# Twelve of 117 score groups exponentiated by VectorE with a polynomial in a fused cross-attention and MoE kernel

### What is the reference?

```python
qkv = (x @ w_qkv.T).reshape(B, N, 3, H, D).transpose(2, 0, 3, 1, 4)
q, k, v = (qkv[0], qkv[1], qkv[2])
kv = context.reshape(B, N_c, 2, H, D).transpose(2, 0, 3, 1, 4)
k = jnp.concatenate([kv[0], k], axis=2)
v = jnp.concatenate([kv[1], v], axis=2)
attn = jnp.einsum('bhnd,bhmd->bhnm', q * scale, k).astype(jnp.float32)
attn = jax.nn.softmax(attn, axis=-1).astype(dtype)
out = jnp.einsum('bhnm,bhmd->bhnd', attn, v)
out = out.transpose(0, 2, 1, 3).reshape(B, N, C) @ w_proj.T + b_proj
# ... x + tanh(g_xattn) * out, then x + tanh(g_ffn) * moe(layernorm(x))
```

### What does the change do?

In each unit, 12 groups (POLY_AT) skip ScalarE. VectorE reads their scores from PSUM, scales them to an fp32 bit pattern held as int32, splits exponent and fraction with bit operations, and evaluates a cubic in Horner form: seven operations of 128 x 1,024 elements per group. The constant factor of the polynomial goes into the values: GpSimd scales the value rows of those groups once. PE's value matmuls join two groups of complementary head pairs, which may be of different tiles, into one set of four column tiles. ScalarE's results now have seven slots in SBUF, the polynomials four. VectorE's buffers lie over those of the preparation, for which it waits. PE's waits for values, ones and last tile move to the matmuls that read them.

```diff
-S_BANKS, P_BANKS = 6, 12
-S_SLOTS, P_SLOTS = S_BANKS // TAKE, P_BANKS // TAKE
+S_SLOTS, P_SLOTS, Y_SLOTS = 3, 7, 4
-LAG = 2
-SUMS_AT = 7
+LAG, POLY_LAG, SUMS_AT = 2, 20, 16
+POLY_AT = (2, 11, 26, 35, 44, 53, 62, 71, 80, 89, 98, 107)
+LUT_AT = tuple(e for e in range(EXPS) if e not in POLY_AT)
+LUT_N, POLY_N = len(LUT_AT), len(POLY_AT)
+LUT_SETS, POLY_SETS = (LUT_N + 1) // 2, POLY_N // 2
...
+            pool.wait_ge(values_done, CT // STAGE)
+            pool.wait_ge(v_self_out, 2)
+            for e in POLY_AT:
+                rows = vres[:, e // 2, :, :].rearrange("p (g w a) d -> p g w (a d)", w=2, a=2)[:, :, e % 2, :]
+                nc.gpsimd.tensor_scalar(rows, rows, LEAD / 2, None, ALU.mult).then_inc(v_scaled, 1)
...
+            def slot_free(n):
+                u, e = n // EXPS, n % EXPS
+                if e in POLY_AT:
+                    pe.wait_ge(taken, u * POLY_N + poly_number(e) + 1)
+                else:
+                    pe.wait_ge(exp_done, u * LUT_N + lut_number(e) + 1)
...
                 if n >= S_SLOTS:
-                    pe.wait_ge(exp_done, n - S_SLOTS + 1)
+                    slot_free(n - S_SLOTS)
...
-                last.then_inc(scores_ready, 1)
+                last.then_inc(poly_scores if e in POLY_AT else scores_ready, 1)
...
+            def accumulate(u, j, v, p, start, stop):
+                return nc.tensor.matmul(O[32 * j:32 * j + D + 1, u % 2, :], v, p, start=start, stop=stop, tile_position=(0, 32 * j))
+
+            def lut_values(u, k):
+                g, slot = u // 2, (u0 + u) * LUT_N + 2 * k
+                if k == 0:
+                    if u >= 2:
+                        pe.wait_ge(linv_done, u0 + u - 1)
+                    elif u == 0 and base == 0:
+                        pe.wait_ge(values_done, CT // STAGE)
+                        pe.wait_ge(pool_step, 8)
+                if k == LUT_SETS - 1:
+                    pe.wait_ge(exp_done, slot + 1)
+                    pe.wait_ge(last_values_in, 16 * GH)
+                    ...
+                else:
+                    pe.wait_ge(exp_done, slot + 2)
+                    for j in range(GH):
+                        i = 0 if LUT_AT[2 * k] % 2 == j // 2 else 1
+                        last = accumulate(u, j, vres[:, LUT_AT[2 * k + i] // 2, GH * g + j, :],
+                                          probs[:, TAKE * ((slot + i) % P_SLOTS) + j % 2, :], k == 0, False)
+                last.then_inc(probs_used, 1)
+
+            def poly_values(u, k):
+                g, number = u // 2, (u0 + u) * POLY_N + 2 * k
+                if u == 0 and k == 0:
+                    pe.wait_ge(v_scaled, POLY_N)
+                pe.wait_ge(poly_done, number + 2)
+                for j in range(GH):
+                    i = 0 if POLY_AT[2 * k] % 2 == j // 2 else 1
+                    last = accumulate(u, j, vres[:, POLY_AT[2 * k + i] // 2, GH * g + j, :],
+                                      ybuf[(number + i) % Y_SLOTS][:, j % 2, :], False, k == POLY_SETS - 1)
+                last.then_inc(poly_used, 1)
+
+            def values(u, e):
+                for e, before in ((e, u), (e + EXPS, u - 1)):
+                    if not 0 <= before < UNITS:
+                        continue
+                    if e - LAG in LUT_AT and (lut_number(e - LAG) % 2 == 1 or e - LAG == EXPS - 1):
+                        lut_values(before, lut_number(e - LAG) // 2)
+                    if e - POLY_LAG in POLY_AT and poly_number(e - POLY_LAG) % 2 == 1:
+                        poly_values(before, poly_number(e - POLY_LAG) // 2)
...
             for u in range(UNITS):
                 for e in range(EXPS):
                     scores(u, e)
-                    completed(u, e - LAG)
+                    values(u, e)
                     if e == SUMS_AT and u:
                         spread_sums(u - 1)
...
-            pe.wait_ge(pool_step, 8)
-            pe.wait_ge(values_done, CT // STAGE)
-            pe.wait_ge(last_values_in, 16 * GH)
             pe.wait_ge(q_stack_in, 16 * (2 * SLOTS + 2))
             attention_pe(pe, 0)
...
+            def take(d):
+                u, e = d // POLY_N, POLY_AT[d % POLY_N]
+                dve.wait_ge(poly_scores, d + 1)
+                if d >= Y_SLOTS:
+                    dve.wait_ge(poly_used, (d - Y_SLOTS) // 2 + 1)
+                s0 = TAKE * ((u * EXPS + e) % S_SLOTS)
+                nc.vector.tensor_scalar(ybuf[d % Y_SLOTS].bitcast(I32), S[:, s0:s0 + TAKE, :], LOG2E * 2.0 ** 23, -2.0 ** 30,
+                                        ALU.mult, ALU.max).then_inc(taken, 1)
+
+            def fraction(d):
+                ...
+                nc.vector.tensor_scalar(wbuf[d % 2].bitcast(I32), ybuf[d % Y_SLOTS].bitcast(I32), FRACTION, ONE,
+                                        ALU.bitwise_and, ALU.bitwise_or).then_inc(fraction_done, 1)
+
+            def power(d):
+                ...
+                nc.vector.tensor_scalar(y, y, EXPONENT, HALF_RANGE, ALU.bitwise_and, ALU.bitwise_xor).then_inc(power_done, 1)
+
+            def horner1(d):
+                ...
+                nc.vector.scalar_tensor_tensor(out=hbuf[d % 2], in0=w, scalar=B3, in1=w, op0=ALU.add, op1=ALU.mult).then_inc(horner, 1)
+            ...
+            def scale(d):
+                y = ybuf[d % Y_SLOTS]
+                dve.wait_ge(horner, 3 * d + 3)
+                dve.wait_ge(power_done, d + 1)
+                nc.vector.scalar_tensor_tensor(out=y, in0=hbuf[d % 2], scalar=B0, in1=y, op0=ALU.add, op1=ALU.mult).then_inc(poly_done, 1)
...
             for u in range(UNITS):
-                copy_out(u)
-                invert(u)
-                normalise(u)
+                for i in range(POLY_N):
+                    d = first + u * POLY_N + i
+                    take(d)
+                    if u and i == 1:
+                        copy_out(u - 1)
+                    if d > first:
+                        horner2(d - 1)
+                    fraction(d)
+                    if d > first:
+                        horner3(d - 1)
+                    power(d)
+                    if d > first:
+                        scale(d - 1)
+                    horner1(d)
+                    if u and i == 1:
+                        invert(u - 1)
+                        normalise(u - 1)
...
+            for slot in range(4):
+                dve.wait_ge(parts_out[slot], outs(BLOCKS - 1 - (BLOCKS - 1 - slot) % 4 + 4))
+            dve.wait_ge(wpt_out, 16)
             attention_dve(dve, 0)
```

More of the change, by code:

```diff
@@ L49 @@
 EXPS = (BANKS + TAKE - 1) // TAKE
-S_BANKS, P_BANKS = 6, 12
-S_SLOTS, P_SLOTS = S_BANKS // TAKE, P_BANKS // TAKE
+S_SLOTS, P_SLOTS, Y_SLOTS = 3, 7, 4
 UNITS = 2 * GROUPS
-LAG = 2
-SUMS_AT = 7
+LAG, POLY_LAG, SUMS_AT = 2, 20, 16
[3 more added lines that the diff above has]
+LUT_SETS, POLY_SETS = (LUT_N + 1) // 2, POLY_N // 2
+LOG2E = 1.4426950408889634
+B0, B1, B2, B3 = 37.67976145513931, 23.053950114241847, 12.310574311297644, -0.15702560426936218
+LEAD = 0.013534167995951817
+FRACTION, ONE, EXPONENT, HALF_RANGE = 0x007FFFFF, 0x3F800000, 0x7F800000, 0x40000000
 SLOT_BLOCKS = TT + EXPERTS - 1
@@ L108, in program @@
         ctx_sb = work[:, 0:CT * 2 * C].rearrange("p (t c) -> p t c", c=2 * C)
-        probs = work[:, 0:P_BANKS * BANK].rearrange("p (b q) -> p b q", b=P_BANKS)
-        Uraw = work[:, 12 * BANK:14 * BANK].rearrange("p (s q) -> p s q", s=2)
-        U = work[:, 14 * BANK:14 * BANK + GROUPS * TOKENS].rearrange("p (g q) -> p g q", g=GROUPS)
+        probs = work[:, 0:P_SLOTS * TAKE * BANK].rearrange("p (b q) -> p b q", b=P_SLOTS * TAKE)
+        Uraw = work[:, 14 * BANK:16 * BANK].rearrange("p (s q) -> p s q", s=2)
+        U = work[:, 16 * BANK:16 * BANK + GROUPS * TOKENS].rearrange("p (g q) -> p g q", g=GROUPS)
         kst_free = kst[:, :, :].rearrange("p b k -> p (b k)").bitcast(F32)
@@ L143, in program, with pair_of @@
         xs = sb("xs", [P, TT, C])
-        xn = sb("xn", [P, TT, C])
-        xT = sb("xT", [P, TOKENS])
-        qsc = xn[:, :, :].rearrange("p t c -> p (t c)")
+        scratch = sb("scratch", [P, 14 * BANK])
+        parts = scratch[:, 0:6 * BANK].bitcast(BF16).rearrange("p (n i k) -> p n i k", n=4, i=3)
+        xn = scratch[:, 6 * BANK:8 * BANK].rearrange("p (t c) -> p t c", t=TT)
+        xT = scratch[:, 8 * BANK:10 * BANK]
+        wq_sb = scratch[:, 10 * BANK:10 * BANK + 3 * C].rearrange("p (i c) -> p i c", i=3)
+        wT = scratch[:, 10 * BANK + 3 * C:10 * BANK + 6 * C]
+        wp_sb = scratch[:, 10 * BANK + 6 * C:10 * BANK + 7 * C]
+        wpT_sb = scratch[:, 10 * BANK + 7 * C:10 * BANK + 8 * C]
+        def pair_of(first):
+            return scratch[:, first * BANK:(first + 2) * BANK].rearrange("p (j q) -> p j q", j=2)
+        spare = work[:, 24 * BANK:26 * BANK].rearrange("p (j q) -> p j q", j=2)
+        ybuf = [pair_of(0), pair_of(2), pair_of(4), spare]
+        wbuf = [pair_of(6), pair_of(8)]
+        hbuf = [pair_of(10), pair_of(12)]
+        qsc = scratch[:, 6 * BANK:8 * BANK]
```

(86 more changed lines are left out.)

### What does the profiler show before the change?

How to read it: one execution, slowest core, us unless ns; L and a number is a source line. 1 busy time by engine, 2 the same in 40 slices (tenths; PEclk the granted TensorE clock), 3 DMA queues, 4 the chain that set the end, 5 groups by cost and what they waited for, 6 DMA issues and landing times.

```text
span 1072.2 us, 15156 instructions
## 1 busy us (share of the span) xinstructions
PE 853.2 (80%) x6195; PEld 189.8 (18%) x6195; DVE 123.1 (11%) x224; ACT 912.9 (85%) x1057; POOL 70.5 (7%) x70
## 2 busy tenths in 40 slices
PE   2512888888888888888888888888888888887867
PEld 2302111111111111111111111111111111113556
DVE  5451000010001000100010001000100010002525
ACT  2630899999999999999999999999999999994124
POOL 4550000000000000000000000000000000000135
PEclk9855899999999999999999999999999999998579
DMA  6953530000004400000034000000000000001530
GB/s 181 276 169 74 122 64 2 1 1 1 1 1 56 53 1 1 1 2 1 2 50 59 2 1 1 1 1 1 1 1 2 1 1 1 1 1 25 164 110 15
DMA packets 35499, 38.82 MB, mean 36 GB/s; under 512 B 2838, under 2 KB 32057, under 8 KB 34656
## 3 DMA queue, kind: packets, MB, share of 16 engines
q1 hardware_dynamic: 34560, 36.21, 14.9%
q0 software_dynamic: 864, 1.59, 0.4%
HBM read 27.47 MB, written 10.77 MB: 36 GB/s over the span
## 4 chain that ended last, share of the span: by engine, by line
ACT 44%; issue 33%; PE 13%; DMA 4%; DVE 3%; POOL 2%; SPq 1%; POOLq 0%; ACTq 0%; DVEq 0%
ACT work L798 43%; PE O L595 5%; PE S L574 2%; DMA k_parts<-parts 2%; PE S L765 2%; DMA vlast<-in_ctx_dram 2%; PE S L774 1%; PE O L611 1%; DVE xn L894 1%; PE O L634 1%; POOL slot_rows L540 1%; POOL parts L502 1%; DVE work L975 0%; ACT parts L833 0%; SPq L336 0%
## 5 line engine op out<-in xcount | busy, mean ns | idle before, releaser
L798 ACT ACTIVATE work<-S 128x1024 f32<-128x1024 f32 x936 | 857.1, 1194 | 48.0 <-PE S L574 47.2
L595 PE MATMUL O<-work,vres 128*9 128x512 f32 x3712 | 486.7, 596 | 112.8 <-ACT work L798 111.9
L574 PE MATMUL S<-qst,kst 51*128 51x512 bf16 x1856 | 283.5, 383 | 20.2 <-DMA vlast<-in_ctx_dram 19.8
L574 PEld LDWEIGHTS S<-qst,kst 51*128 51x128 bf16 x1856 | 54.1, 94 | 420.0 <-ACT work L798 398.1
L595 PEld LDWEIGHTS O<-work,vres 128*9 128x9 f32 x3712 | 55.1, 88 | 339.3 <-ACT work L798 335.5
L908 DVE COPY work<-O 128x512 f32<-128x512 f32 x8 | 5.5, 692 | 816.9 <-PE O L595 816.9
L525 POOL PARTITION_ALL_REDUCE lall<-lneg x1 | 0.4, 380 | 905.2 <-DVE lneg L983 905.2
L874 ACT ACTIVATE kst<-S,b_now 128x128 f32<-128x128 f32 x60 | 17.1, 368 | 37.3 <-PE S L765 37.3
L913 DVE RECIPROCAL rest<-O 128x512 f32<-128x512 f32 x8 | 26.8, 3346 | 0.0
L822 ACT ACTIVATE parts<-S 128x512 bf16<-128x512 f32 (+1 forms) x15 | 8.7, 585 | 15.4 <-DMA k_parts<-parts 14.0
L544 POOL DMA_INDIRECT out_dram<-vres x15 | 19.7, 1312 | 24.4 <-DVE vres L1112 18.8
(11 more groups left out here) (140 smaller groups left out, 249.1 us busy)
## 6 DMA issues: line engine op xcount, KB each, us to landing
kst<-k_parts SPq DMA_DIRECT2D x36, 236.0 KB
work<-in_ctx_dram SPq DMA_DIRECT2D x10, 640.0 KB, 6.6
k_parts<-parts SPq DMA_DIRECT2D x14, 384.0 KB, 5.7
kst<-in_L_ffn_w_dram SPq DMA_DIRECT2D x16, 256.0 KB, 4.5
slot_rows<-blank SPq DMA_DIRECT2D x15, 129.0 KB, 3.3
vres<-slot_rows SPq DMA_DIRECT2D x5, 387.0 KB, 6.2
kst<-k_parts SPq DMA_DIRECT2D x12, 140.0 KB
qst<-q_parts SPq DMA_DIRECT2D x12, 128.0 KB
```

The costliest lines, as they stand in the source:

```text
L574: last = nc.tensor.matmul(S[:, bank, :], kst[r, 2 * (g % 2) + j // 2, t * P:(t + 1) * P], qst[r, 2 * g + j // 2, half * HALF:(half + 1) * ...
L595: last = nc.tensor.matmul(O[32 * j:32 * j + D + 1, half, :], v, probs[:, b % P_BANKS, :], start=(t == 0), stop=(t == NT - 1), tile_positio ...
L798: nc.scalar.activation(probs[:, p0:p0 + count, :], S[:, s0:s0 + count, :], ACT.Exp).then_inc(exp_done, 1)
```

### What were the times without the change?

| what | value |
|---|---|
| time, median of 3 | 1069.58 us (1069.3 to 1073.16) |
| profiled execution: time, span | 1074.08 us, 1072.2 us |
| ACT busy | 912.9 us, 85% |
| PE busy | 853.2 us, 80% |
| DVE busy | 123.1 us, 11% |
| POOL busy | 70.5 us, 7% |
| mean granted TensorE clock | 0.947 |

### Did it help?

The edit cost 1.9% of the run time.

| | time, median | ratio to before, 95% interval |
|---|---|---|
| before | 1070.53 us | |
| after | 1090.96 us (1088.49 to 1095.21) | 1.0192, 1.0153 to 1.023 |

The profiled execution of after took 1088.49 us, its span is 1086.6 us, the mean granted clock 0.940. The change makes the kernel 20 us slower, 1.9%, and the interval lies wholly above 1.

What follows compares the result with a forecast made beforehand. ScalarE set the pace before; after, all three engines were to end near 96 us per unit. Stalls made units about 102 us, 42 us less, perhaps 50; start gained 3, drain cost 2: 1,022 us, range 990 to 1,062.

Steps and rivals of the forecast that it cites:

- allowance of 5 to 6 us of stalls per unit: Attention units: three score slots, one held until VectorE has taken it, prevent balance; 5 to 6 us of stalls per unit.
- 105 exponentials of 0.916 us per unit, 88 us to be had: ScalarE, each unit: 12 groups fewer leave 96.2 us of about 107.2; at best 88 us less over 8 units.
- VectorE at 7.5 us per group: VectorE, each polynomial group: five operations at 1.22 us, two bit operations at 0.7 us; 90 us per unit.
- The way to no gain that the prediction named: VectorE: bit operations at 1.22 us, 8.5 us per group, 108 us per unit, kernel about 1,075 us; no separate chance.
- The start gains 3 us: Before attention: scores may begin earlier, but the sixth group needs a polynomial slot and VectorE waits; some 3 us gained.
- The drain costs 2 us: Kernel's end: the last polynomial pair drains longer, costing about 2 us.

### Why was the prediction wrong?

The forecast was 1,022 us (990 to 1,062); measured were 1,091 us, against 1,070.5 us before. The step that failed is the allowance of 5 to 6 us of stalls per unit: they took 14.0 us. (The attention is eight units of 117 score groups; VectorE has 12 groups of each.)

**The main cause.** PE's stream had, once per two of ScalarE's groups, a value set that waits for the newest exponential, and the scores that ScalarE needs next stood behind it. The wait, the 0.98 us set and the time until ScalarE could take the new scores came to 1.5 us. Before the change ScalarE had two exponentials of its own, 1.83 us, to cover them. A polynomial group keeps one of three score slots but gives ScalarE nothing to do, so one exponential, 0.92 us, had to cover them, and didn't: mostly 0.59 us of idling after each of the 96 polynomial groups, and often 0.27 us more. In mid-unit 18 score groups, 16 of them ScalarE's, took 16.47 us after, and 18 of ScalarE's took 16.5 before: there the exponentials taken from ScalarE were wholly given back. Shown by one number: with value matmuls three groups behind the scores instead of two the changed kernel, with the same instructions, took 1043.9 instead of 1091.0 us.

The Trainium skill ("TensorE: Matmul & The Clock Gate", section "Step-by-step: what each phase is for") says that only weight loads are pulled ahead and that "MATMULs themselves stay in program order". The trace of after agrees: one exponential both released a value set and freed a score slot; the set started at 505.16 us and the scores for that slot at 506.14 us, behind it.

**Point by point.**

- *105 exponentials of 0.916 us per unit, 88 us to be had.* The work did fall: ScalarE was busy 787.1 instead of 857.1 us. It is 18 us more than 840 x 0.916 = 769.4 us, since an exponential next to a gap takes 1.02 us, and there were 173 gaps.
- *Stalls of 5 to 6 us per unit.* Mis-sized. From the first to the last exponential it was 881.2 us; less 769.4 us that is 14.0 us per unit. Of this about 10.9 us are the mid-unit gaps (16.47 - 16 x 0.916 = 1.81 us, six times a unit). The reason given was off as well: it was a slot held until VectorE has taken it, but the trace shows no score matmul waiting for that. The trace of before had what was needed to see it: per two groups PE ran the scores of both and one value set, waiting 0.25 us for ScalarE in front of the set. The prediction compared sums of busy time and never laid the order of one polynomial group out in time.
- *VectorE at 7.5 us per group.* Right: 1.22 us per reading or two-input step, 0.69 us per bit operation. The Trainium skill ("VectorE: DVE Perf Modes", section "Mode 2×_2P — use both read ports for one tensor") says that a single-source fp32 operation within SBUF reads through both ports and so gives two results per cycle. The trace agrees for the int32 bit operations too: 0.688 us for 1,024 elements, against 1.22 us for a two-input step. The way to no gain that the prediction named, slow bit operations, did not happen.
- *No price was put on the order within VectorE's stream.* Each group is finished only after the next one is taken. Where a unit's second and third polynomial groups are 15 apart, the first pair came late: PE waited about 1.55 us, and ScalarE idled 1.69 to 1.78 us in six units and 2.75 us in two, in which PE's granted clock had fallen to 0.50. With the arithmetic left out the kernel took 1072.5 us, 18 us less, and the mid-unit gaps were unchanged. This is what turned no gain into a loss.
- *The start gains 3 us.* In the profiled executions the scores began at 105.38 instead of 108.84 us, but the kernel before with only its value sets later, and all old waits ahead of the attention, began at 105.16 us. It is not shown that moving the waits brought anything. The reason given was also off: not the sixth group but the very first scores wait, for a fill of O behind VectorE's DMA wait.
- *The drain costs 2 us.* From the end of the last exponential to the flag after the sums it was 10.2 instead of 9.1 us, so 1.1 us. It is no matter of the polynomial's arithmetic: without that it was 10.0 us.

What stays open: with the value sets of ScalarE's groups and those of the polynomial groups each one score group later the kernel took 1024.1 us, but from the first to the last exponential it is still 816.6 us, 47 us more than 769.4. The 0.27 us gaps and those at the changes of unit are seen, but no run took them away. Nor is it shown why PE's clock fell in two of eight units and not in the others.

### What carries over to other kernels?

When work is moved off the engine that sets the pace, lay the in-order stream of its feeder out in time around one moved piece: how much work of its own has the pacing engine in hand, and what stands ahead of the instruction that brings the next? A sum of busy times says only what is possible. Put instructions that wait for the pacing engine's newest result one step later than their release where buffers allow; here this was a change of one constant and worth 47 us, and 7.5 us even in the kernel before. Then look at the places where the spacing of the moved pieces is uneven: one late pair per unit cost 16 to 18 us here.

### What did the runs show of the hardware?

- A gap costs more than its idle time: an exponential that stands alone took 1.02 to 1.03 us, against 0.917 us apart in a run. Three gaps of 0.59, 0.59 and 0.27 us sum to 1.45 us, but 18 groups lost 1.81 us, so each break cost another 0.12 us.
- After a wait of 1.54 to 1.55 us for VectorE, PE's granted clock was 0.50 (1.2 GHz) over the next 1.9 us in two of eight units, and its set of eight value matmuls took 1.90 us; in the other six units, after waits of 1.54 to 1.64 us, the same set took 1.04 to 1.05 us.
- VectorE's traffic did not measurably slow the other engines' instructions: with VectorE busy 73% of the span and, without the polynomial, 31%, the period was 16.47 us, the value matmuls of ScalarE's groups took 598 and 596 ns and the exponentials 1,036 and 1,038 ns.
- The DMAs that gate the attention landed at different times from one profiled execution to the next, with first scores from 102.56 to 108.84 us. Differences of a few microseconds at the start can't be read from one profile of each kernel.
